# A graph layer's node stage: the software pipeline's distances between engines made shorter

## The edit

On ACT the squares move to the residual's step (distance 5 to 4), ahead of them goes the output tile (distance 20 to 13) and a block's square root, and the square root for rms follows the squares at once. On POOL the scaling of x goes from distance 6 to 4, the output tiles from 18 to 12. On DVE q and z go from distance 7 to 5 and the statistics from 8 to 6; a block's seven small operations, which were spread over six steps, now stand between the large ones of two steps; the special order for the last two blocks goes away, and the shares of the last blocks' output tiles among POOL, ACT and DVE are set anew. The number of tiles and the arithmetic stay.

```diff
@@ POOL, node_step
-                m, s = n - 6, (u - 6) % 4
+                m, s = n - 4, (u - 4) % 4
...
-                m, v = n - 18, (u - 18) % ZR
+                m, v = n - 12, (u - 12) % ZR
...
                     if isinstance(B, int) and B == BLOCKS - 1:
-                        tiles = ()
+                        tiles = range(2, 2 + int(m < STEPS - 1))
@@ ACT, node_step
-                m, v, s = n - 6, (u - 6) % ZR, (u - 6) % 4
-                if live(m, STEPS):
-                    act.wait_ge(ssq_ready, at(m + 1))
-                    need(act, xsc_ready, m - 3)
-                    act.activation(rms[:, s, :], ssq[:, v // SPB, s * TB:s * TB + TB], ACT.Sqrt, bias=rms_eps[:, 0:1],
-                                   scale=1.0 / D).then_inc(rms_ready, 1)
                 m, s = n - 2, (u - 2) % 2
...
-                m, v, s = n - 5, (u - 5) % ZR, (u - 5) % 4
+
+                m, v = n - 13, (u - 13) % ZR
                 if live(m, STEPS):
-                    act.wait_ge(res_ready, at(m + 1))
-                    if s == 0:
-                        need(act, variance_ready, m // SPB - 3)
-                    for j in range(TB):
-                        last = act.activation(squares[:, s, j, :], res[:, s, j, :], ACT.Square,
-                                              accum_out=ssq[:, v // SPB, s * TB + j:s * TB + j + 1])
-                    last.then_inc(ssq_ready, 1)
-
-                m, v = n - 20, (u - 20) % ZR
-                if live(m, STEPS):
...
+                k, c = (n - 11) // SPB, ((u - 11) // SPB) % 4
+                if u % SPB == 3 and live(k, BLOCKS):
+                    act.wait_ge(variance_ready, at(k + 1))
+                    need(act, rstd_ready, k - 1)
+                    act.activation(spread[:, c % 2, :], variance[:, c % 2, :], ACT.Sqrt, bias=ln_eps[:, 0:1],
+                                   scale=1.0 / D).then_inc(spread_ready, 1)
+                m, v, s = n - 4, (u - 4) % ZR, (u - 4) % 4
+                if live(m, STEPS):
+                    act.wait_ge(res_ready, at(m + 1))
+                    if s == 0:
+                        need(act, variance_ready, m // SPB - 3)
+                    for j in range(TB):
+                        last = act.activation(squares[:, s, j, :], res[:, s, j, :], ACT.Square,
+                                              accum_out=ssq[:, v // SPB, s * TB + j:s * TB + j + 1])
+                    last.then_inc(ssq_ready, 1)
+                    act.wait_ge(ssq_ready, at(m + 1))
+                    need(act, xsc_ready, m - 3)
+                    act.activation(rms[:, s, :], ssq[:, v // SPB, s * TB:s * TB + TB], ACT.Sqrt, bias=rms_eps[:, 0:1],
+                                   scale=1.0 / D).then_inc(rms_ready, 1)
@@ DVE, node_step
-                k, c = (n - 12) // SPB, ((u - 12) // SPB) % 2
-                if u % SPB == 0 and live(k, BLOCKS):
+                k, c = (n - 10) // SPB, ((u - 10) // SPB) % 4
+                whole = u % SPB == 2 and live(k, BLOCKS)
+                if whole:
...
-                m, s = n - 7, (u - 7) % RR
+                m, s = n - 5, (u - 5) % RR
...
+                if whole:
+                    dve.wait_ge(parts_ready, at(k + 1))
+                    dve.scalar_tensor_tensor(between[:, c % 2, :], apart2[:, c % 2, :], 32.0, apart2[:, c % 2, :],
+                                             ALU.mult, ALU.mult).then_inc(between_ready, 1)
...
-                m, v = n - 8, (u - 8) % ZR
+                m, v = n - 6, (u - 6) % ZR
...
+                f, g = (n - 11) // SPB, ((u - 11) // SPB) % 4
+                scaling = u % SPB == 3 and live(f, BLOCKS)
+                if scaling:
+                    dve.wait_ge(spread_ready, at(f + 1))
+                    need(dve, fin_last, (f - 3) * SPB)
+                    dve.reciprocal(rstd[:, g, :], spread[:, g % 2, :]).then_inc(rstd_ready, 1)
+
-                m, v = n - 7, (u - 7) % ZR
+                m, v = n - 5, (u - 5) % ZR
...
-                m, v = n - 20, (u - 20) % ZR
-                if late(m // SPB) and m < STEPS:
+                m, v = n - 12, (u - 12) % ZR
+                if isinstance(m, int) and (BLOCKS - 1) * SPB <= m < STEPS:
```

More of the change, by code:

```diff
@@ L386, in live @@
             return not isinstance(n, int) or 0 <= n < total
-        def late(B):
-            return isinstance(B, int) and B >= BLOCKS - 2
         def block_loads(B, ring):
@@ L437, in store_step @@
             c, w = k * TB, min(TB, LASTC - k * TB)
-            eng.wait_ge(fin_dve, SPB + k + 1)
+            eng.wait_ge(fin_ready, B * SPB + min(k + 1, SPB - 1))
+            eng.wait_ge(fin_dve, k + 1)
             eng.wait_ge(fin_last, B * SPB + min(k + 1, SPB - 1))
@@ L540, in node_block @@
                             store_step(sp, C, o, k)
-                        sp.wait_ge(fin_dve, 2 * SPB)
+                        sp.wait_ge(fin_dve, SPB)
                         sp.dma_start(out[NPP * P:N, :], on[0:NREM, o, LASTC, :]).then_inc(out_sent[o], 16)
@@ L545, in node_block @@
                         need(sp, fin_last, (C + 1) * SPB)
-                        if late(C):
-                            sp.wait_ge(fin_dve, SPB)
                         sp.dma_start(out_main[:, bass.ds(at(C * BN), BN), :], on[:, o, :, :]).then_inc(out_sent[o], 16)
@@ L614, in node_step @@
             def node_step(n, u):
-                m, s = n - 6, (u - 6) % 4
+                m, s = n - 4, (u - 4) % 4
                 if live(m, STEPS):
-                    _, xsl, _, h = place(m, u - 6)
+                    _, xsl, _, h = place(m, u - 4)
                     pool.wait_ge(rms_ready, at(m + 1))
@@ L624, in node_step @@
                     last.then_inc(xsc_ready, 1)
-                m, v = n - 18, (u - 18) % ZR
+                m, v = n - 12, (u - 12) % ZR
                 if live(m, STEPS):
-                    B, o, h = m // SPB, ((u - 18) // SPB) % OR, ((u - 18) % SPB) * TB
+                    B, o, h = m // SPB, ((u - 12) // SPB) % OR, ((u - 12) % SPB) * TB
                     tiles = range(TB - 1 if not isinstance(B, int) or B < SPLIT else 2)
                     if isinstance(B, int) and B == BLOCKS - 1:
-                        tiles = ()
+                        tiles = range(2, 2 + int(m < STEPS - 1))
                     if h == 0:
@@ L641, in node_step @@
                         last.then_inc(fin_ready, 1)
-            run(pool, STEPS, SPB * XR, node_step, tail=18, head=3)
+            run(pool, STEPS, SPB * XR, node_step, tail=12, head=3)
         @block.scalar
@@ L722, in _ @@
                            ).then_inc(fin_scaled, 1)
[L726 to L730, removed]
-            def node_step(n, u):
-                m, v, s = n - 6, (u - 6) % ZR, (u - 6) % 4
-                if live(m, STEPS):
-                    act.wait_ge(ssq_ready, at(m + 1))
-                    need(act, xsc_ready, m - 3)
-                    act.activation(rms[:, s, :], ssq[:, v // SPB, s * TB:s * TB + TB], ACT.Sqrt, bias=rms_eps[:, 0:1],
-                                   scale=1.0 / D).then_inc(rms_ready, 1)
+            def node_step(n, u):
                 m, s = n - 2, (u - 2) % 2
@@ L748, in node_step @@
                     act.activation(hn[:, s, :], ps[2 + s][:, :], ACT.Relu, bias=b1n_c[:, 0:1]).then_inc(hn_ready, 1)
[L749 to L754, removed]
-                m, v, s = n - 5, (u - 5) % ZR, (u - 5) % 4
-                if live(m, STEPS):
-                    act.wait_ge(res_ready, at(m + 1))
-                    if s == 0:
-                        need(act, variance_ready, m // SPB - 3)
-                    for j in range(TB):
-                        last = act.activation(squares[:, s, j, :], res[:, s, j, :], ACT.Square,
-                                              accum_out=ssq[:, v // SPB, s * TB + j:s * TB + j + 1])
-                    last.then_inc(ssq_ready, 1)
-                m, v = n - 20, (u - 20) % ZR
-                if live(m, STEPS):
-                    B, o, h = m // SPB, ((u - 20) // SPB) % OR, ((u - 20) % SPB) * TB
-                    share = 1 if not isinstance(B, int) or B < SPLIT else 2 if B < BLOCKS - 2 else 1 if B < BLOCKS - 1 else 2 if m < STEPS - 1 else 0
+                m, v = n - 13, (u - 13) % ZR
+                if live(m, STEPS):
+                    B, o, h = m // SPB, ((u - 13) // SPB) % OR, ((u - 13) % SPB) * TB
+                    share = 1 if not isinstance(B, int) or B < SPLIT else 2 if B < BLOCKS - 1 else int(m < STEPS - 1)
                     act.wait_ge(offset_ready, at(B + 1))
@@ L777, in node_step @@
                         last.then_inc(fin_last, 1)
-            run(act, STEPS, SPB * XR, node_step, tail=20, head=3)
+                k, c = (n - 11) // SPB, ((u - 11) // SPB) % 4
[17 more added lines that the diff above has]
+                                   scale=1.0 / D).then_inc(rms_ready, 1)
+            run(act, STEPS, SPB * XR, node_step, tail=13, head=3)
             for k in range(SPB // 2, SPB):
@@ L990, in _ @@
```

(47 more changed lines are left out.)

## What the kernel has to compute

```python
deg = jnp.maximum(jnp.zeros((n,)).at[dst].add(1.0), 1.0)
edge_weight = (deg[src] * deg[dst]) ** (-0.5)
edge_msg = relu(edge_attr @ W1e + b1e) @ W2e + b2e
agg = segment_sum((x[src] + edge_msg) * edge_weight[:, None], dst, n)
combined = (1.0 + gin_eps) * x + agg
h = relu(combined @ W1n + b1n) @ W2n + b2n
res = h + x                                   # "res" in the kernel
rms = rsqrt(mean(res * res) + RMS_EPS)
z = x + res * rms * rms_w
out = (z - mean(z)) / sqrt(var(z) + 1e-5)
```

## The kernel as it stood

| | |
|---|---|
| median of three runs (lowest to highest) | 1995.55 us (1995.15 to 1997.92) |
| profiled execution: its own time, its span | 1993.91 us, 1992.1 us |
| busy share of the span: PE, DVE, ACT, POOL | 73%, 64%, 53%, 65% |
| x-scaling `xsc`, POOL, x784 | 376 ns each |
| squares, ACT, x784: ACTIVATE and read of the sum | 449 and 342 ns each |
| residual `res`, DVE, x196 | 677 ns each |
| statistics, DVE, x784 | 273 ns each |
| PE waits longest for, in the node stage | nothing over 0.3 us |

### Profiler output for the unedited kernel

How to read it: one execution, slowest core, us unless ns; L and a number is a source line. 1 busy time by engine, 2 the same in 40 slices (tenths; PEclk the granted TensorE clock), 3 DMA queues, 4 the chain that set the end, 5 groups by cost and what they waited for, 6 DMA issues and landing times. The chain is left out here.

```text
span 1992.1 us, 33705 instructions
## 1 busy us (share of the span) xinstructions
PE 1461.7 (73%) x7442; PEld 887.1 (45%) x7563; DVE 1284.8 (64%) x4160; ACT 1054.0 (53%) x3889; POOL 1300.2 (65%) x2146
## 2 busy tenths in 40 slices
PE   2113994576677667777867778674799999999994
PEld 1001552233333333333433334332677777777773
DVE  2002997455565445555555555544499999999998
ACT  1002991133333333333333333323699999999997
POOL 7772002366556665566666666666389999999997
PEclk7556996787788877787878778876899999999997
DMA  7887200112111112111122111230457777677773
GB/s 277 312 294 285 89 0 18 47 56 77 50 52 57 55 55 62 63 56 55 55 65 67 55 55 56 62 123 31 176 186 284 267 278 289 263 281 279 271 282 153
DMA packets 63860, 275.61 MB, mean 138 GB/s; under 512 B 17737, under 2 KB 20211, under 8 KB 39344
## 3 DMA queue, kind: packets, MB, share of 16 engines
q1 hardware_dynamic: 38066, 230.80, 31.2%
q0 software_dynamic: 25136, 43.60, 7.6%
q10 hardware_dynamic: 590, 0.53, 0.1%
HBM read 154.37 MB, written 128.19 MB: 142 GB/s over the span
## 5 line engine op out<-in xcount | busy, mean ns | idle before, releaser
L1131 PE MATMUL bank<-digits,picks 128*128 128x512 f16 x1568 | 467.2, 452 | 216.4 <-DVE picked L925 133.1
L588 POOL DMA_INDIRECT agg_scratch<-scaled,sca_i x390 | 390.4, 1001 | 334.7 <-ACT scaled L713 230.4
L581 POOL DMA_INDIRECT xs<-in_x,src_x x391 | 382.7, 979 | 285.1 <-DVE fin_i L904 165.5
L925 DVE SCALAR_TENSOR_TENSOR picked<-iota_h,src_lo,bank 128x512 f16<-128x512 f16 x392 | 289.5, 740 | 203.6 <-remote 168.4
L691 ACT ACTIVATE he<-bank,b1e_c 128x512 f32<-128x512 f32 x98 | 67.4, 687 | 587.7 <-remote 444.1
L1131 PEld LDWEIGHTS bank<-digits,picks 128*128 128x128 f16 x1568 | 170.7, 111 | 430.2 <-issue 330.3
L843 DVE TENSOR_SCALAR picks<-highq,high_no 128x512 f16<-128x512 f16 x392 | 144.6, 370 | 279.9 <-remote 274.1
L622 POOL TENSOR_SCALAR xsc<-xn,rms 128x128 f32<-128x128 f32 x784 | 279.6, 376 | 58.8 <-DVE z L1074 18.0
L761 ACT ACTIVATE squares<-res 128x128 f32<-128x128 f32 x784 | 259.8, 449 | 0.0
L1108 PE MATMUL bank<-oh_hi,steps 128*128 128x512 f16 x392 | 143.6, 406 | 150.6 <-issue 62.0
L637 POOL TENSOR_SCALAR on<-z,neg_mean,rstd 128x128 f32<-128x128 f32 x564 | 247.1, 450 | 1.4 <-issue 1.4
(11 more groups left out here) (153 smaller groups left out, 2376.2 us busy)
## 6 DMA issues: line engine op xcount, KB each, us to landing
agg_scratch<-zeros SPq DMA_DIRECT2D x48, 1024.0 KB
xn<-in_x SPq DMA_DIRECT2D x48, 1024.0 KB
out<-on SPq DMA_DIRECT2D x48, 1024.0 KB, 4.9
ag<-agg_scratch SPq DMA_DIRECT2D x47, 1024.0 KB, 6.8
highq<-src_high_scratch SPq DMA_DIRECT2D x24, 512.0 KB
ea<-in_edge_attr SPq DMA_DIRECT2D x21, 512.0 KB
xs<-in_x,src_x POOLq DMA_INDIRECT x391
agg_scratch<-scaled,sca_i POOLq DMA_INDIRECT x390
```

The costliest lines, as they stand in the source:

```text
L581: pool.indirect_dma_start(out=xs[:, b % XS, j, :], out_offset=None, in_=x, in_offset=bass.IndirectOffsetOnAxis(ap=src_x[:, t:t + 1], axis= ...
L588: pool.indirect_dma_start(out=agg_rows, out_offset=bass.IndirectOffsetOnAxis(ap=sca_i[:, t:t + 1], axis=0), in_=scaled[:, b % SR, j, :], i ...
L925: return dve.scalar_tensor_tensor(picked[:, j, :, :], iota_h[:, 0:LOW].unsqueeze(1).to_broadcast([P, 2, LOW]), src_lo[:, b * TB + j:b * TB ...
L1131: last = pe.matmul(ps[COUNTS[tile]][:, :], picks[:, s, c, tile * P:(tile + 1) * P], digits[:, c, :, :].rearrange("p d l -> p (d l)"), star ...
```

## A guess before measuring

The prediction took ACT to become the bound in the node stage. Its terms, 1995.5 + 61 - 8, gave about 2048 us; it forecast 2046 us, range 2003 to 2068.

## On the chip

Slower: a run takes 4.7% more time than it did.

The changed kernel takes 2090.0 us (median of 10 runs, 2071.41 to 2099.04) against 1995.35 us before (median of 10): a ratio of 1.047, with a 95% interval of 1.043 to 1.0509. It is slower by about 95 us.

What follows compares the result with a forecast made beforehand.

Steps and rivals of the forecast that it cites:

- the sum's two terms: Node stage: +61 us from ACT's idle wait over 196 steps, and 8 us less at the end, added to 1995.5 us.
- ACT has no gap to take the root's wait from, so it becomes the bound: Node stage: ACT, already full, becomes the bound at about 3.15 us a step in place of 2.84.
- The wait costs 0.31 us a step, +61 us: On ACT, rms's square root waits for the last sum's read: about 0.31 us idle a step, +61 us over 196 steps.
- The end is 8 us shorter: Tail behind PE's last work: statistics two steps and output tiles six or seven steps nearer the residual save 8 us.
- The other side: ACT's back-to-back rows hide slack, PE stays the bound, only the tail counts: about 1987 us; chance of faster 0.16.

## Review

### Why the prediction was wrong

The forecast was slower, about 2046 us (the sum's own terms give 2048) and at most 2068; it is 2090. Of the sum's two terms one held and one was twice too large, and the largest cause was not in it. The direction was right, but about seven tenths of the loss came from that other cause, so as to this share it was luck: without it the changed kernel was 1.3% slower than the kernel before (2008.85 us), not the 2.5% of the forecast.

**The main cause, not foreseen: the code of ACT's loop is fetched anew in each pass, and ACT stands still for 6 to 7 us each time.** The sum put this at nothing. It makes about 64 of the 90 us that the node stage gained in the profiled executions (586.1 us before, 676.1 after, from ACT's first copy of a step's transposed rows to the end). With ACT's loop moved by 16 instructions, by waits that are met already, the changed kernel does the same work in the same order 63.8 us faster, and code fetches between passes and gaps of 6 to 7 us are gone. In the changed kernel itself, ACT was busy for 98.5 us of the 100 up to the first branch back, and for 83.4 of 100 later on.

Two things met. First, the change makes ACT's code ahead of the loop longer, and the 279 instructions of a pass come to lie where they are fetched anew: the kernel before, moved by 25 instructions, fetched five packets of 8 KB a pass too; moved by 35, it fetched none. Second, the square root that waits for ACT's own sum now stands just ahead of the branch back, so ACT has no work queued when the branch comes. The kernel before shows what this is worth: the place alone cost 20 us, a wait for its own sum ahead of the branch alone cost 1 to 2 us, and both together cost about 71 us. Queued work explains less than half of that jump. Without the wait, 2.3 us of work ran on during the return, which took 4.9 us from the branch to the next pass; with the wait nothing ran on, and the return itself took 8.5 us. In the changed kernel it took 6.2 to 7.5 us. That its root is what makes these returns long is carried over from the old order; it was not tried in the new one.

Part of the price is PE's. ACT stood for 53 us at the returns and for about 10 us soon behind them, waiting for residuals that PE was late with: together nearly the 64 us. Behind a gap PE's first multiply took 2.08 us in place of 1.02, and the granted clock of a stretch of 100 us was 0.93, against 1.00 without the fetches.

The Trainium skill, "Runtime: NRT & Kernel Launch", section "Instruction fetch mechanics", says that a taken branch whose target is not in the current window of fetched code has to wait for a fetch of it. The trace agrees: the gap begins at the branch back, and four packets of 8 KB start between 1.4 us ahead of it and 8.3 us behind it. Of crossing from one block of code to the next, without a branch, the same section says that the cost is mostly hidden. The trace agrees there too: in the kernel before, code packets came until 1567 us, ahead of the first branch back at 1579 us, and ACT had no idle time put down to "issue". At the branch back the cost was not hidden even with work queued: the gap was 2.4 us.

**ACT has no gap to take the root's wait from, so it becomes the bound: right.** Before the change an output tile ran on ACT between the squares and the root and covered the root's wait; now nothing does. With the fetches taken away by moving the loop, a step took 2.94 us on ACT in place of 2.79, and a block of four 11.95 us in place of 11.36. From 1550 to 1960 us ACT then waited for no other engine, while POOL waited 39.8 us for the root and DVE 19.7 us for PE.

**The wait costs 0.31 us a step, +61 us: this step failed by its size.** The root waits 0.13 us more behind the read than another instruction would (0.22 us from the read's start in place of 0.09), and a block of four steps came out 0.59 us longer, which over 49 blocks makes about 29 us. With the output tile put back between squares and root, 21 us came back; the rest reappeared as another wait of 0.2 us a block. The 0.31 took the end of the read, recorded with a duration of 0.40 us in the middle of the stage, for the time before which the root could not start. The same read at the start of the stage of the kernel before, in ACT's timeline, while ACT still waited for PE now and then:

```profile
1415.88 0.19 ACT L761 ACTIVATION_READ_ACCUMULATOR squares<-res 128x1 f32 x1
1416.11 0.30 ACT L737 ACTIVATE rms<-ssq,rms_eps 128x4 f32<-128x4 f32 x1
```

There the read lasts 0.19, and the root, with no output tile yet between, starts 0.23 us behind the read's start: the changed kernel's wait, shown in the trace before. The distances between starts were the same at both times (0.29 us from one square to the next); only the recorded ends had moved out.

**The end is 8 us shorter: right, with 6.5.** From ACT's last cT to the end it takes 25.4 us in place of 31.9, and 5.4 of the 6.5 us lie ahead of the end of the last statistics, as the forecast had it with statistics two steps nearer. One reading was off by a microsecond: PE's last multiply in the kernel before ended at 1965.1 us, not at 1964.

**The other side, that ACT's rows hide slack and only the end counts, at 1987 us: did not come.** The wait did cost less than half of what the recorded end of the read promised, but what was left of it was not hidden: without the fetches the changed kernel took 2008.85 us, 1.3% more than the kernel before, in spite of the shorter end.

What stays open: why a return costs two waits for code, and why the second was 2.1 us in the old order with work queued, 3.7 to 4.8 us in the changed kernel and about 6 us in the old order with the wait ahead of the branch. A changed kernel with its loop left in place but with work queued ahead of the branch was not tried.

### What to carry to other kernels

When an engine's idle time is put down to "issue" and comes once in each pass of its loop, look at the packets of the instruction queue between passes: if there are any, move the loop by a few instructions that cost nothing and measure again before believing anything about the order of the work. Where the loop's code is fetched at the branch back, don't let its last step end in a wait for the engine's own result: it made a gap of 8.2 us out of one of 2.4 here. And take the price of a wait for an engine's own result from rows where an instruction does wait for it (0.23 us from the read's start, early in the stage), and the price of an instruction from the distance between starts; the duration from the middle of the full stretch, 0.40 us, gave a wait over twice too long.

### What the runs showed of the hardware

- A loop of 279 instructions on ACT was not fetched between passes at two of three places tried with the old order, and was fetched at 5 packets of 8 KB a pass at the third, ten instructions away. From first to last cT the difference for one and the same order was 20 us, and 70 us where the branch followed a wait.
- The recorded duration of one and the same ACT instruction, the read of a sum, was 0.19 us at the start of the stage and 0.40 us further on, with equal distances between starts. Behind a gap of 2.4 us in the kernel before, moved by 25 instructions, it was back at 0.19 to 0.20.
- A wait for an engine's own result just behind it cost 0.13 us on ACT in each step, but ahead of a branch whose target had to be fetched it made a gap of 8.2 us out of one of 2.4 us; the queued work that it took away was 2.3 us.
- Behind a gap of 6.1 us PE's granted clock was 0.50 for 3 us, and its first multiply took 2.08 us in place of 1.02.
